# A selective-scan and mixture-of-experts layer on eight cores: order of the first state steps, fillers, splits and transfers

### What is the reference?

```python
# x: (4, 256, 256), ctx: (4, 256, 128); 16 states, 256 inner channels, 32 experts of 96 units
def ssm(h, z):
    x = h @ in_proj_w.T                                   # (b, 256 channels, 256 steps)
    u = silu(causal_conv4(x, conv_w) + conv_b)
    dt_low, Bm, Cm = split(u @ x_proj_w.T, [8, 16, 16])
    dt = softplus(dt_low @ dt_proj_w.T + dt_proj_b)
    A = -exp(A_log)                                       # (256, 16)
    for t in steps:
        state = state * exp(dt[t] * A) + dt[t] * u[t] * Bm[t]
        y[t] = state @ Cm[t]
    return (y + D * u) * silu(z)

def moe(h):
    logits = h @ gate_w.T                                 # top 8 of 32, softmax over them
    return sum_e w[e] * (silu(h @ w_gate[e].T) * (h @ w_up[e].T)) @ w_down[e].T

x = x + tanh(g_xattn) * ssm(ctx, layernorm(x))
x = x + tanh(g_ffn) * moe(layernorm(x))
```

### Which lines change?

- The sync queue waits until the first transfer (context, input weights, convolution) has landed before it issues any other.
- Step 1's arguments use a bank for each half (4 and 7), with a semaphore for each; its exponential and its multiplication go half by half. ScalarE copies `dtT` ahead of the second half's `full_decay`, and makes `tail` ahead of `first_own(1)`.
- GpSimd normalizes `zn` after `leave(1)` instead of before it. On TensorE, `states(3)` comes before the products of steps 0 and 1, and the start of `Y` goes behind it.
- 6 fillers in the convolution instead of 4, three of them between the two groups of small matmuls; 8 instead of 7 at the normalization.
- `split_high_down(1)` moves from before the normalization to behind it, `split_high(4)` behind the first two `silu`, `split_high_down(2)` behind the first `keep_hidden`.

```diff
@@ -41,7 +41,7 @@
 CM = CU // P
 M = CHUNKS * CM
 
-FILL_START, FILL_CONV, FILL_U, FILL_SOFTPLUS, FILL_DT, FILL_STEP, FILL_NORM = 8, 4, 0, 1, 1, 1, 7
+FILL_START, FILL_CONV, FILL_U, FILL_SOFTPLUS, FILL_DT, FILL_STEP, FILL_NORM = 8, 6, 0, 1, 1, 1, 8
 
 def columns(parts):
     at, cols = 0, {}
@@ -186,6 +186,9 @@
         def args(s):
             return ps[:, 4 + (s + 1) % 2, :]
 
+        def first_args(h):
+            return ps[:, (4, 7)[h], 0:PAIR * P]
+
         def drives(s):
             return ps[:, (s + 1) % 2, :]
 
@@ -244,6 +247,7 @@
             sem("tail_ready"))
 
         dA0_ready, dA0_cut, driven0, scanned0 = sem("dA0_ready"), sem("dA0_cut"), sem("driven0"), sem("scanned0")
+        args_first, ET_first = sem("args_first"), sem("ET_first")
         args_ready, ET_ready, ED_ready, S_ready = (sem("args_ready"), sem("ET_ready"), sem("ED_ready"),
                                                    sem("S_ready"))
         dA_ready, b_ready, c_ready, driven, scanned, prod_done, y_added = (
@@ -274,6 +278,7 @@
         @block.sync
         def _(sp):
             sp.dma_start(pk1[:, :], first).then_inc(first_in, 16)
+            sp.wait_ge(first_in, 16)
             sp.dma_start(ident[:, :], eye).then_inc(ident_in, 16)
             sp.dma_start(xzs[:, :, :], xz).then_inc(xz_in, 16)
             sp.dma_start(pk2[:, :], later).then_inc(later_in, 16)
@@ -344,15 +349,10 @@
             pool.wait_ge(later_in, 16)
             nc.gpsimd.tensor_tensor(diagD[:, :, :], ident[:, :].unsqueeze(1).to_broadcast([P, H, P]),
                                     c2("D").unsqueeze(2).to_broadcast([P, H, P]), ALU.mult).then_inc(diagD_ready, 1)
-            pool.wait_ge(z_rstd, 1)
-            for h in range(H):
-                nc.gpsimd.tensor_scalar(zn[:, h, :], xzs[:, h, 0:T], mv1[:, h, 0:1], rs1[:, h:h + 1], ALU.subtract,
-                                        ALU.mult).then_inc(zn_ready, 1)
-
             def leave(s):
 
-                pool.wait_ge(ET_ready, s)
                 for h in range(H):
+                    pool.wait_ge(ET_first, h + 1)
                     nc.gpsimd.tensor_tensor(
                         ET[:, s - 1, h, :, :], ET[:, s - 1, h, :, :],
                         duT[:, h * P:(h + 1) * P].unsqueeze(1).to_broadcast([P, PAIR, P]),
@@ -360,7 +360,7 @@
 
             def leave_both(s):
 
-                pool.wait_ge(ET_ready, s)
+                pool.wait_ge(ET_ready, s - 1)
                 nc.gpsimd.tensor_tensor(
                     ET[:, s - 1, :, :, :], ET[:, s - 1, :, :, :],
                     duT[:, :].rearrange("p (h d) -> p h d", h=H).unsqueeze(2).to_broadcast([P, H, PAIR, P]),
@@ -368,6 +368,10 @@
 
             pool.wait_ge(duT_kept, 1)
             leave(1)
+            pool.wait_ge(z_rstd, 1)
+            for h in range(H):
+                nc.gpsimd.tensor_scalar(zn[:, h, :], xzs[:, h, 0:T], mv1[:, h, 0:1], rs1[:, h:h + 1], ALU.subtract,
+                                        ALU.mult).then_inc(zn_ready, 1)
             leave_both(2)
             diagonals(5)
             leave_both(3)
@@ -469,20 +473,20 @@
             nc.scalar.activation(Bh[:, :], pBh, ACT.Copy, scale=c1("flag")).then_inc(Bh_kept, 1)
             full_decay(0)
             first_own(0)
-            full_decay(1)
             act.wait_ge(dtT_psum, 1)
             nc.scalar.activation(dtT[:, :], pdtT, ACT.Copy).then_inc(dtT_kept, 1)
-            first_own(1)
+            full_decay(1)
             act.wait_ge(tail_psum, 1)
             for h in range(H):
                 nc.scalar.activation(tail[:, h, :], ptail[:, h * T:(h + 1) * T], ACT.Identity,
                                      bias=dt[:, h, T:T + 1]).then_inc(tail_ready, 1)
+            first_own(1)
             act.wait_ge(duT_psum, 1)
             nc.scalar.activation(duT[:, :], pduT, ACT.Copy).then_inc(duT_kept, 1)
 
             def hist_decay(s):
 
-                act.wait_ge(args_ready, s)
+                act.wait_ge(args_ready, s - 1)
                 nc.scalar.activation(ET[:, s - 1, :, :, :].rearrange("p h k d -> p (h k d)"), args(s),
                                      ACT.Exp).then_inc(ET_ready, 1)
 
@@ -493,7 +497,10 @@
                                                scale=Aneg[:, h * NS + n:h * NS + n + 1])
                 ins.then_inc(dA_ready, 1)
 
-            hist_decay(1)
+            for h in range(H):
+                act.wait_ge(args_first, h + 1)
+                nc.scalar.activation(ET[:, 0, h, :, :].rearrange("p k d -> p (k d)"),
+                                     first_args(h), ACT.Exp).then_inc(ET_first, 1)
             own_decay(2)
             own_decay(3)
             hist_decay(2)
@@ -533,7 +540,7 @@
                 if c % 2:
                     act.wait_ge(scanned, STEPS - 1)
                 else:
-                    act.wait_ge(args_ready, STEPS - 1)
+                    act.wait_ge(args_ready, STEPS - 2)
                 nc.scalar.activation(wd_parts(c)[:, 0, :, :], wd[:, c * CM:(c + 1) * CM, :],
                                      ACT.Copy).then_inc(high_down, 1)
 
@@ -545,7 +552,6 @@
             split_high_down(0)
             split_high(2)
             split_high(3)
-            split_high_down(1)
 
             act.wait_ge(eps_set, 1)
             act.wait_ge(x_mean, 1)
@@ -558,7 +564,7 @@
             nc.scalar.activation(xhi[:, 0, :], pxT(0), ACT.Copy).then_inc(xhi0_ready, 1)
             act.wait_ge(xn_ready, H)
             nc.scalar.activation(x2[:, :], xp, ACT.Copy).then_inc(x2_kept, 1)
-            split_high(4)
+            split_high_down(1)
             act.wait_ge(nmx_ready, 1)
             nc.scalar.activation(ex[:, :], lg[:, :], ACT.Exp, bias=nmx[:, 0:1]).then_inc(ex_ready, 1)
 
@@ -576,9 +582,11 @@
 
             silu(0)
             silu(1)
-            split_high_down(2)
+            split_high(4)
             for c in range(CHUNKS):
                 keep_hidden(c)
+                if c == 0:
+                    split_high_down(2)
                 if c + 2 < CHUNKS:
                     silu(c + 2)
                 if c + 5 < CHUNKS:
@@ -826,9 +834,10 @@
             for k in range(H):
                 ins = mm(pWc[:, k * DI:(k + 1) * DI], dtw[:, 1, k * P:(k + 1) * P], dtw[:, 0, :], start=True, stop=True)
             ins.then_inc(Wc_ready, 1)
+            keep_awake(7, FILL_CONV // 2)
             for h in range(H):
                 mm(pv(h), dtw[0:1, 2, h * P:(h + 1) * P], ones[:, :], start=True, stop=False)
-            keep_awake(7, FILL_CONV)
+            keep_awake(7, FILL_CONV - FILL_CONV // 2)
 
             pe.wait_ge(Wc_kept, 1)
             for k in range(H):
@@ -898,10 +907,12 @@
                 pe.wait_ge(diag_ready, H * s)
                 if s == 2:
                     pe.wait_ge(duT_kept, 1)
-                elif s > 2:
-                    pe.wait_ge(ET_ready, s - 2)
+                elif s == 3:
+                    pe.wait_ge(ET_first, H)
+                elif s > 3:
+                    pe.wait_ge(ET_ready, s - 3)
                 i = PAIR * (s - 1)
-                return mm(args(s)[:, h * PAIR * P:(h + 1) * PAIR * P], tail[:, h, :],
+                return mm(first_args(h) if s == 1 else args(s)[:, h * PAIR * P:(h + 1) * PAIR * P], tail[:, h, :],
                           diagA[:, h, i:i + PAIR, :].rearrange("p k d -> p (k d)"), start=True, stop=True)
 
             def states(s):
@@ -937,8 +948,7 @@
             keep_awake(7, 1)
             for h in range(H):
                 pe.wait_ge(tail_ready, h + 1)
-                ins = exponents(1, h)
-            ins.then_inc(args_ready, 1)
+                exponents(1, h).then_inc(args_first, 1)
             c_rows(0)
             b_rows(1)
             for h in range(H):
@@ -949,13 +959,6 @@
                 ins = exponents(3, h)
             ins.then_inc(args_ready, 1)
             states(2)
-
-            mm(Y, zeros[:, :].to_broadcast([P, P]), zeros[:, :].to_broadcast([P, DI]), start=True, stop=True,
-               skip_group_check=True)
-            pe.wait_ge(diagD_ready, 1)
-            for h in range(H):
-                mm(Y[:, h * P:(h + 1) * P], u[:, h, T:L], diagD[:, h, :], start=False, stop=True,
-                   skip_group_check=True)
 
             for s in range(2, STEPS):
                 if s + 2 < STEPS:
@@ -965,11 +968,18 @@
                 if s in (2, 4):
                     b_rows(s // 2 + 1)
                 if s >= STEPS - 2:
-                    pe.wait_ge(ET_ready, STEPS - 1)
+                    pe.wait_ge(ET_ready, STEPS - 2)
                     keep_awake(4, 2)
                 if s in (2, 4, 6):
                     c_rows(s // 2)
                 if s == 2:
+                    states(3)
+                    mm(Y, zeros[:, :].to_broadcast([P, P]), zeros[:, :].to_broadcast([P, DI]), start=True, stop=True,
+                       skip_group_check=True)
+                    pe.wait_ge(diagD_ready, 1)
+                    for h in range(H):
```

(4 more changed lines are left out.)

### What does the profiler show before the change?

The page is one execution under the profiler, slowest core; times in us unless marked ns, Lnnn a source line. Parts: engine busy times, 40 slices in busy tenths (PEclk is TensorE's granted clock), DMA queues, the critical chain, the costliest instruction groups (busy, mean ns, idle before and its releaser), DMA issues.

```text
span 76.8 us, 1345 instructions; the slowest of 8 cores (72.8 to 76.8 us)
## 1 busy us (share of the span) xinstructions
PE 68.4 (89%) x427; PEld 48.9 (64%) x427; DVE 54.8 (71%) x116; ACT 52.1 (68%) x107; POOL 57.3 (75%) x63
## 2 busy tenths in 40 slices
PE   5999899986989999999969259999999999999950
PEld 2366277956867899897735045466867768687840
DVE  1016790889958977999996378379995989985640
ACT  3318473996697995759999869556989884743400
POOL 2033994299589999564599999999699999999000
PEclk9999956999999999999999997589999999999999
DMA  0999998999999999896000000000000000000001
GB/s 2 266 152 224 304 307 288 349 320 297 319 336 343 382 326 301 320 344 260 15 0 0 0 0 0 0 0 0 0 0 0 9 0 0 0 0 0 0 0 68
DMA packets 2438, 10.62 MB, mean 138 GB/s; under 512 B 376, under 2 KB 888, under 8 KB 2176
## 3 DMA queue, kind: packets, MB, share of 16 engines
q1 hardware_dynamic: 2416, 10.52, 43.8%
q10 hardware_dynamic: 16, 0.02, 0.4%
HBM read 10.41 MB, written 0.13 MB: 137 GB/s over the span
## 4 chain that ended last, share of the span: by engine, by line
PE 68%; ACT 17%; DVE 5%; issue 3%; POOL 2%; DVEq 0%; POOLq 0%; ACTq 0%
PE ps L1036 10%; PE ps L1013 8%; PE ps L1012 8%; PE ps L904 7%; PE ps L1016 7%; ACT early L526 7%; PE ps L914 6%; PE ps L814 5%; PE ps L837 4%; PE ps L1025 3%; PE ps L822 2%; ACT dA L455 2%; PE ps L924 2%; ACT ET L486 2%; ACT dA L492 1%
## 5 line engine op out<-in xcount | busy, mean ns | idle before, releaser
L306 POOL TENSOR_TENSOR diagA<-ident,Aneg 128x256 f32<-128x256 f32 x14 | 8.2, 612 | 4.0 <-DVE Aneg L596 4.0
L814 PE MATMUL ps<-zeros 128*128 128x512 bf16 x31 | 10.2, 445 | 0.9 <-POOL zeros L295 0.9
L388 POOL TENSOR_TENSOR early<-wgu,early 128x768 f16<-128x768 f32 x6 | 9.7, 1642 | 0.8 <-ACT early L526 0.8
L364 POOL TENSOR_TENSOR ET<-ET,duT 128x512 f32<-128x512 f32 x6 | 7.6, 1270 | 2.8 <-ACT ET L486 2.8
L786 DVE SCALAR_TENSOR_TENSOR softplus<-ps,we,softplus 128x96 f32<-128x96 f32 x32 | 7.9, 306 | 2.5 <-PE ps L1016 2.5
L691 DVE TENSOR_TENSOR_SCAN X<-dA,ps 128x512 f32<-128x512 f32 x7 | 8.5, 1215 | 1.4 <-PE ps L914 1.4
L492 ACT ACTIVATE dA<-dt,Aneg 128x127 f32<-128x127 f32 x28 | 8.8, 390 | 0.0
L394 POOL TENSOR_TENSOR dA<-wd,dA 128x768 f16<-128x768 f32 x4 | 8.0, 2006 | 0.0
L394 POOL TENSOR_TENSOR diagA<-wd,diagA 128x768 f16<-128x768 f32 x4 | 8.0, 2002 | 0.0
L914 PEld LDWEIGHTS ps<-Bh,ET 128*128 128x128 f32 x56 | 6.9, 191 | 1.2 <-issue 1.0
L904 PE MATMUL ps<-diagA,tail 128*128 128x256 f32 x28 | 7.6, 393 | 0.0
(11 more groups left out here) (155 smaller groups left out, 170.4 us busy)
## 6 DMA issues: line engine op xcount, KB each, us to landing
wgu<-w_gu SPq DMA_DIRECT2D x8, 768.0 KB, 17.6
wd<-w_dn SPq DMA_DIRECT2D x2, 1536.0 KB, 19.8
pk<-first SPq DMA_DIRECT2D x1, 280.0 KB, 3.6
xzs<-xz SPq DMA_DIRECT2D x1, 256.0 KB, 3.3
pk<-later SPq DMA_DIRECT2D x1, 193.0 KB, 5.2
xrs<-xr SPq DMA_DIRECT2D x1, 128.0 KB, 15.0
out<-softplus SPq DMA_DIRECT2D x1, 128.0 KB, 1.8
ident<-eye SPq DMA_DIRECT2D x1, 64.0 KB, 3.4
```

The lines of the kernel that those rows point to most:

```text
L306: nc.gpsimd.tensor_tensor(diagA[:, h, i:i + PAIR, :], ident[:, :].unsqueeze(1).to_broadcast([P, PAIR, P]), Aneg[:, h * NS + PAIR * s:h * N ...
L388: nc.gpsimd.tensor_tensor(lo.rearrange("p k c -> p (k c)"), wgu[:, c, w, :, :].rearrange("p k c -> p (k c)"), hi.rearrange("p k c -> p (k ...
L814: ins = mm(ps[:, bank, :], zeros[:, :].to_broadcast([P, P]), zeros[:, :].to_broadcast([P, 512]), start=True, stop=True, skip_group_check=True)
```

### What were the times without the change?

| | |
|---|---|
| time, median of 3 runs | 78.15 us (78.15 to 78.17) |
| the profiled execution: time, span of its slowest core (7) | 78.54 us, 76.8 us |
| spans of cores 0 to 7 | 72.8, 75.5, 76.6, 72.9, 76.6, 73.5, 73.4, 76.8 us |
| granted clock of cores 0 to 7 | 1.0, 0.954, 0.955, 1.0, 0.955, 0.999, 1.0, 0.956 |
| busy, core 7 | PE 89%, POOL 75%, DVE 71%, ACT 68% |
| chain that ended last | PE 68%, ACT 17%, DVE 5% |

### Faster or slower?

Run time went up by 3.4%.

The changed kernel took 80.93 us (median of 4 runs, 80.89 to 80.99) against 78.16 us for the kernel before beside it: a ratio of 1.034 with a 95% interval of 1.030 to 1.038, so it is slower by about 2.8 us. In the profiled execution the cores took 74.3 to 79.2 us, at granted clocks of 0.977 to 0.935; core 3 was the slowest. In some executions of every kernel here one die ran longer at a lower granted clock, so the times of the experiments are those of the other executions, with their number beside them.

A forecast was written before the change was run, and what follows sets the result against it. Bounds: two TensorE half-clock dips and a dependent chain through scans and normalization. 78.15 less 1.4 (chain) less 1.6 (first dip) gives 75.15, predicted 75.2 us, range 73.3 to 76.9 us.

The forecast's parts named there:

- a shorter chain: Scans and normalization: 0.8 us from the shorter path to the first states plus about 0.6 us from a moved split, together 1.4 us.
- a clock dip at the convolution: TensorE at half clock, 9.6 to 13.0 us on core 7; fillers should close the gap and remove it, worth 1.6 us.
- one dip at the normalization: TensorE's second half-clock dip, 47 to 52 us on core 7, about 1.6 us; left in, as some core may keep it.
- the moved normalization: GpSimd's normalization put behind: part of the path winning at most 0.96 us, 0.8 us expected because GpSimd must still do it.
- The weight split on ScalarE: Statistics end at 42.81 us, ScalarE is in a split until 43.55 us; moving that split frees about 0.6 us.
- The gap ahead of the normalized transpose: TensorE's 1.82 us gap shrinks by 0.6 us and one filler of about 0.25 us, to about 1 us.
- The rival named in the prediction: Identity matrix arrives about 7.8 us, delays the convolution's sum 1.6 us; with a further dip about 79.5 us; any slower outcome 0.08.
- the later transfers have slack: Transfers issued after the first landing: claimed to have slack; earlier arrival of the first was to give little.

### Why was the prediction wrong?

The prediction said 75.2 us, faster: 1.4 us from a shorter chain, 1.6 us from a clock dip at the convolution that would vanish, and one dip at the normalization that would stay. The kernel took 80.93 us instead of 78.16 us.

**The step that failed: the moved normalization was taken for work off the path.** The change puts GpSimd's normalization of `zn` behind its multiplication for step 1. The prediction saw that GpSimd must still do it and only took some 0.2 us off the gain for that. It did not follow what it would hold up: GpSimd's multiplication for step 2 (`leave_both(2)`) ends later relative to the first states, TensorE stands idle for 0.94 us ahead of the second ones, and on five of eight cores of the profiled execution the granted clock then fell to half, for 10.2 us on the slowest core. That is the main cause of the loss. With four idle matmuls put into this gap, and all else of the change kept, the kernel took 77.6 us; with the normalization alone put back it took 76.5 to 76.9 us; with the normalization alone moved in the kernel before it took 81.1 us; the kernel before took 77.2 to 78.2 us beside all three. The prediction counted only the dips that it saw in the trace of before. It asked whether the change would remove one, and not whether it would make a new one.

The Trainium skill, page TensorE: Matmul & The Clock Gate, section What's actually happening, says that "the default state is throttled, and activity releases the throttle". This case agrees in kind: 0.94 us of missing work among the states was followed by a granted clock of 0.50 on five of eight cores, and filler matmuls in the same place kept it at 1.00 there on all eight.

**What made it long.** The prediction gave the new place of the third states, ahead of the products, no price. With that order put back and the gap kept, the kernel took 78.8 us and the half-clock stretches all ended after some 3.5 us instead of up to 10.2 us. With the gap closed or filled, the new order brought no stretch. So about 1.2 us belong to the gap with the old order (78.8 less 77.6 us), and 1.3 to 2.1 us more to the gap together with the new order: 2.1 us if 80.9 us is set against 78.8 us as it stands, 1.3 us if the ratio of 1.034 is put on the 77.4 us that the kernel before took on that chip. The split is an estimate from a few executions.

**The chain got shorter, but not at the end.** From the first product with the convolution's result to the start of the last scan, a core that stayed at full clock up to there needed 27.52 us before (8.59 to 36.11 us) and 27.17 us after (9.26 to 36.43 us): 0.35 us gained where 0.8 us were forecast. With the normalization put back it was 26.32 us (9.40 to 35.72 us), so the moved job ate 0.85 us of a gain of 1.2 us. The weight split on ScalarE that the change moves behind the normalization was to free 0.6 us; from the start of the last scan to the logarithm of the variance it went from 4.82 us to 4.63 us, 0.2 us. The prediction compared the end of the statistics with the end of that split, and took ScalarE to be free without it. It was not: on core 3 after, the two splits that stand ahead of it run from 43.74 to 46.60 us, the statistics end at 46.05 us (45.87 + 0.18), and the logarithm starts at 46.49 us with no idle time of ScalarE ahead of it. The gap ahead of the normalized transpose, forecast to shrink from 1.82 to about 1 us, was still 1.42 us.

**What came back behind the normalization.** With the normalization put back, a core at full clock needed 30.05 us from the first matmul of the experts' gate weights to the end (42.95 to 73.0 us); before it was 29.28 us (43.52 to 72.8 us). Of these lost 0.77 us, 0.74 us are a wait of TensorE for VectorE's split of weights into f16 parts, which the core before does not have:

```profile
49.24 0.32 PE L1022 MATMUL ps<-early,xhi 128*128 128x384 f16 x1 [0.74 <-DVE early L781]
```

VectorE's split runs beside one of GpSimd's. The timeline of core 0 before:

```profile
46.36 1.64 POOL L394 TENSOR_TENSOR dA<-wd,dA 128x768 f16<-128x768 f32 x1
...
47.54 1.28 DVE L773 TENSOR_TENSOR early<-wgu,early 128x768 f16<-128x768 f32 x1
```

and of core 3 after, with such a wait of 0.82 us:

```profile
52.66 1.65 POOL L398 TENSOR_TENSOR dA<-wd,dA 128x768 f16<-128x768 f32 x1
...
52.99 2.13 DVE L781 TENSOR_TENSOR early<-wgu,early 128x768 f16<-128x768 f32 x1
...
55.47 0.32 PE L1022 MATMUL ps<-early,xhi 128*128 128x384 f16 x1 [0.82 <-DVE early L781]
```

VectorE's split ended 0.82 us after GpSimd's had ended, in both (48.82 against 48.00 us, 55.12 against 54.31 us). It now begins near the start of GpSimd's instead of near its end, lasts 0.85 us longer, and TensorE waits 0.82 us for it. The Trainium skill, page SBUF — State Buffer, section Who interferes with whom, says that a VectorE instruction with two SBUF inputs contends with a GpSimd instruction that reads SBUF, and that whoever issues first holds the shared ports for its whole instruction; these rows agree. With the normalization put back, VectorE's split came 1.50 us earlier than before, counted from the first product with the convolution's result, and GpSimd's only 0.65 us (they began at 46.85 and 46.52 us there), so the two engines have moved against each other. This is read from the traces; no run took it apart.

On the chip where the normalization was put back and the gap filled, cores at full clock throughout took 73.6 us in the middle with the gap filled (29 cores, 73.2 to 74.0 us) and 73.4 us before (23 cores, 72.7 to 73.8 us). Three such cores took 72.8 to 73.0 us with the normalization put back. So with the moved job the change gains nothing at the end even without the new stretch.

**The fillers did not remove the dip at the convolution.** The two added matmuls on zeros were to close TensorE's gap there and so to end its stretch at half clock. Before, four cores (1, 2, 4, 7) showed it, after, three (2, 6, 7); at the normalization it was four each time (1, 2, 4, 7). The forecast of 1.6 us for a vanished first dip was wrong on the cores that have it. Their clock fell at 8.4 to 9.3 us, while the fillers ran and ahead of the first product with the convolution's result (9.73 to 9.83 us); cores 4 and 5 kept the full clock through an open gap of 0.55 and 0.53 us at this place. So that gap alone does not decide it, and what does is open. The dip and the new stretch go together in one way: in the four profiled executions with the 0.94 us gap (the changed kernel twice, once without the wait on the sync queue, once with the old order of the third states), 13 of the 16 cores without the dip at the convolution fell to half clock behind the 0.94 us gap, and 3 of the 16 with it. No run shows why.

**The transfers.** The rival named in the prediction, an identity matrix that lands only at 7.8 us and holds up the convolution, did not come: the first transfer landed at 3.5 to 4.0 us (3.6 to 4.3 us before), and the matrix, 1.7 to 2.0 us in flight instead of 2.7 to 3.4 us, was there by 5.3 to 6.1 us on all cores. That was later than GpSimd could have begun before (4.4 to 5.0 us), and cores whose start had been quick began the product with the convolution's result at 9.13 us at the earliest instead of 8.59 us. With all transfers issued at once again, and the rest of the change kept, the kernel took 80.8 to 81.1 us against 80.0 to 81.0 us with the wait, so it does not show in the time. That the later transfers have slack was not right for this one, but it is not the cause.

### What carries over to other kernels?

A job that nobody waits for is not free when it stands in an in-order queue ahead of one that somebody waits for; follow the queue to the next job that another engine needs, and check that one's wait. Where TensorE's clock rises and falls in a kernel, look for gaps that a change makes as well as for those it closes, and try a filler in a new gap before the order is judged. A shorter path in one stage can move two engines against a third that did not get faster (read from the traces here, not tested), so the gain must be followed to the end of the kernel.

### What did the runs show of the hardware?

- On the slowest core of the changed kernel TensorE's granted clock stayed at 0.50 through 9.6 us in which its row says 3.20 of 3.20 us busy in each window.
- With the same program and the same gap of 0.94 us (0.94 to 1.05 us over the cores), five cores of one execution fell to half clock and three did not; in another execution it was two of eight. Behind a gap of 1.31 us, with the normalization alone moved in the kernel before, it was all eight.
- The identity matrix, 64 KB, landed 1.7 to 2.0 us after its issue when the first transfer had already landed, and 2.7 to 3.4 us when issued right behind it.
- VectorE's split of 768 columns ended 0.8 us after the GpSimd split beside it had ended, whether it had started 1.18 us or 0.33 us after that one; it lasted 1.28 us and 2.13 us.
